# Loading the adjacency in quarters and moving the key folding between two layers

## What was changed

The adjacency comes in four DMAs, each with a semaphore of its own, and VectorE and TensorE take each quarter as it lands; each quarter's column sums go to a bank of their own, and VectorE adds the four. The loads for the folding are issued by ScalarE after its part of the scaling. The folding is split: eight matmuls after the first layer, eight after the second, each half copied out by ScalarE in the same gap. `wqpk_sb` gets a buffer of its own. ScalarE takes a root of `eps` at its start. VectorE scales two of the four blocks.

```diff
--- before.py
+++ after.py
@@ -117,7 +117,7 @@
         diags = sb("diags", [P, 2, PE_ROWS, P])
         flat = diags[:, :, :, :].rearrange("p j k n -> p (j k n)")
         hid_relu = flat[:, 0:2 * CHUNKS * SEQ].rearrange("p (j c n) -> p j c n", j=2, c=CHUNKS)
-        wqpk_sb = flat[0:DIM_KEY, 0:2 * HEADS * P]
+        wqpk_sb = sb("wqpk_sb", [DIM_KEY, 2 * HEADS * P])
         keys_sb = sb("keys_sb", [DIM_KEY, 2 * HEADS * P])
         gnn_out = sb("gnn_out", [P, (BATCH * TILES + 1) * P])
 
@@ -191,7 +191,8 @@
 
 
 
-        adj_in, small_in, fold_in, attn_w_in = sem("adj_in"), sem("small_in"), sem("fold_in"), sem("attn_w_in")
+        adj_in = [sem(f"adj_in{m}") for m in range(TILES)]
+        small_in, fold_in, attn_w_in = sem("small_in"), sem("fold_in"), sem("attn_w_in")
         consts_made, mask_made, memsets_made = sem("consts_made"), sem("mask_made"), sem("memsets_made")
 
         adj_plus_i, col_sums, degree_made, degree_root, dinv_made = (
@@ -248,7 +249,8 @@
 
         @block.sync
         def _(sp):
-            sp.dma_start(adj_sb, adj.rearrange("(m p) n -> p m n", p=P)).then_inc(adj_in, 16)
+            for m in range(TILES):
+                sp.dma_start(adj_sb[:, m, :], adj[m * P:(m + 1) * P, :]).then_inc(adj_in[m], 16)
             sp.dma_start(vec_sb[:, :], vecs).then_inc(small_in, 16)
             sp.dma_start(w1_sb[:, :], w1t).then_inc(small_in, 16)
             sp.dma_start(w2_sb[:, :, :], w2t).then_inc(small_in, 16)
@@ -344,15 +346,15 @@
         @block.scalar
         def _(act):
 
-            def make_fold():
-                act.dma_start(wqpk_sb, wqpk_t).then_inc(fold_in, 16)
+            def load_fold():
+                act.dma_start(wqpk_sb[:, :], wqpk_t).then_inc(fold_in, 16)
                 act.dma_start(keys_sb[:, :], keys_t).then_inc(fold_in, 16)
 
-            def evacuate_fold():
-                act.wait_ge(fold_mm, 1)
-                for i in range(4):
+            def evacuate_fold(part):
+                act.wait_ge(fold_mm, part + 1)
+                for i in range(2 * part, 2 * part + 2):
                     last = nc.scalar.activation(
-                        fold[:, 2 * i:2 * i + 2, :, :].rearrange("p h s k -> p (h s k)"), bank[4 + i][:, :], ACT.Copy)
+                        fold[:, 2 * i:2 * i + 2, :, :].rearrange("p h s k -> p (h s k)"), bank[i][:, :], ACT.Copy)
                 last.then_inc(fold_made, 1)
 
             def prepare_adjacency():
@@ -360,9 +362,10 @@
                 act.activation(root[:, :], degree[:, :], ACT.Sqrt).then_inc(degree_root, 1)
 
                 act.wait_ge(dinv_made, 1)
-                for m in range(TILES):
+                for m in range(TILES // 2):
                     act.activation(adj_sb[:, m, :], adj_sb[:, m, :], ACT.Copy,
                                    scale=dinv[:, m:m + 1]).then_inc(adj_scaled, 1)
+                load_fold()
                 ln_root(0, 0)
 
                 for m in range(TILES):
@@ -390,6 +393,7 @@
             def second_layer():
                 act.wait_ge(bn1_var, 1)
                 act.activation(h_std[:, :], h_mv[:, :, 1], ACT.Sqrt, bias=eps[:, :]).then_inc(bn1_std, 1)
+                evacuate_fold(0)
                 act.wait_ge(bn1_made, 1)
                 with act.Fori(0, BATCH // 2) as b2_:
                     for j in range(2):
@@ -433,9 +437,8 @@
                         act.sem_inc(act_gate, 1)
                         fetch_rows(act, u % HEADS, first, count)
 
-            make_fold()
-            evacuate_fold()
             act.wait_ge(memsets_made, 3)
+            act.activation(o_std[:, :], eps[:, :], ACT.Sqrt)
             prepare_adjacency()
             ln_root(1, 1)
             act.wait_ge(small_in, 48)
@@ -446,6 +449,7 @@
 
             act.wait_ge(bn2_made, 1)
             front_y(0)
+            evacuate_fold(1)
             front_root(0)
             front_x2_t(0, 0)
             copy_scores(0, 0)
@@ -504,21 +508,21 @@
         def _(pe):
             mm = nc.tensor.matmul
 
-            def make_fold():
+            def make_fold(part):
                 pe.wait_ge(fold_in, 32)
-                for i in range(2 * HEADS):
+                for i in range(part * HEADS, (part + 1) * HEADS):
                     cols = slice(i * P, (i + 1) * P)
-                    last = mm(bank[4 + i // 4][:, (i % 4) * P:(i % 4 + 1) * P], wqpk_sb[:, cols], keys_sb[:, cols],
+                    last = mm(bank[i // 4][:, (i % 4) * P:(i % 4 + 1) * P], wqpk_sb[:, cols], keys_sb[:, cols],
                               start=True, stop=True)
                 last.then_inc(fold_mm, 1)
 
             def prepare_adjacency():
-                pe.wait_ge(adj_plus_i, 1)
-                for n in range(TILES):
-                    for m in range(TILES):
-                        last = mm(bank[0][:, n:n + 1], adj_sb[:, m, n * P:(n + 1) * P], ones[:, :],
-                                  start=(m == 0), stop=(m == TILES - 1))
-                last.then_inc(col_sums, 1)
+                for m in range(TILES):
+                    pe.wait_ge(adj_plus_i, m + 1)
+                    for n in range(TILES):
+                        last = mm(bank[m][:, n:n + 1], adj_sb[:, m, n * P:(n + 1) * P], ones[:, :],
+                                  start=True, stop=True)
+                    last.then_inc(col_sums, 1)
                 pe.wait_ge(adj_scaled, TILES)
                 for m in range(TILES):
                     for n in range(TILES):
@@ -529,7 +533,6 @@
             def first_layer():
                 pe.wait_ge(adj_t_made, TILES)
                 pe.wait_ge(small_in, 48)
-                pe.wait_ge(fold_made, 1)
 
                 def aggregate(n, j):
                     pe.wait_ge(x_norm_made, n + 3)
@@ -582,14 +585,17 @@
                     pe.wait_ge(late_column_made, late_count(t, h))
                     nc.tensor.transpose(ps_late, late_column[:, :], ident[:, :]).then_inc(late_turned, 1)
 
-            make_fold()
             pe.wait_ge(memsets_made, 3)
             pe.wait_ge(consts_made, 2)
             prepare_adjacency()
             first_layer()
+            pe.wait_ge(h1_made, BATCH)
+            make_fold(0)
             second_layer()
+            make_fold(1)
             front_turn_y(0)
             front_turn_x2(0)
+            pe.wait_ge(fold_made, 2)
             pe.wait_ge(front_done, 1)
             for u in range(SCORES_AHEAD):
                 if u > 0:
@@ -677,26 +683,33 @@
             own = Chain(dve, dve_own)
 
             def degrees():
-                dve.wait_ge(adj_in, 16)
                 dve.wait_ge(consts_made, 2)
                 for m in range(TILES):
+                    dve.wait_ge(adj_in[m], 16)
                     part = adj_sb[:, m, m * P:(m + 1) * P]
-                    own.add(v.tensor_tensor(out=part, in0=part, in1=ident[:, :], op=ALU.add))
-                own.wait()
-                v.reduce_sum(row_sum[:, :], adj_sb, axis=AX.X).then_inc(adj_plus_i, 1)
-                for m in range(TILES):
-                    own.add(v.tensor_tensor(out=diag_tmp[:, m, :], in0=adj_sb[:, m, m * P:(m + 1) * P],
-                                            in1=ident[:, :], op=ALU.mult))
+                    v.tensor_tensor(out=part, in0=part, in1=ident[:, :], op=ALU.add).then_inc(adj_plus_i, 1)
+                    dve.wait_ge(adj_plus_i, m + 1)
+                    own.add(v.reduce_sum(row_sum[:, m:m + 1], adj_sb[:, m, :], axis=AX.X))
+                    own.add(v.tensor_tensor(out=diag_tmp[:, m, :], in0=part, in1=ident[:, :], op=ALU.mult))
                 own.wait()
                 own.add(v.reduce_sum(diag_sum[:, :], diag_tmp, axis=AX.X))
                 own.wait()
                 own.add(v.tensor_tensor(out=row_sum[:, :], in0=row_sum[:, :], in1=diag_sum[:, :], op=ALU.subtract))
-                own.wait()
-                dve.wait_ge(col_sums, 1)
-                v.tensor_tensor(out=degree[:, :], in0=bank[0][:, 0:TILES], in1=row_sum[:, :],
+                for m in range(TILES - 1):
+                    own.wait()
+                    dve.wait_ge(col_sums, m + 1)
+                    own.add(v.tensor_tensor(out=row_sum[:, :], in0=bank[m][:, 0:TILES], in1=row_sum[:, :],
+                                            op=ALU.add))
+                own.wait()
+                dve.wait_ge(col_sums, TILES)
+                v.tensor_tensor(out=degree[:, :], in0=bank[TILES - 1][:, 0:TILES], in1=row_sum[:, :],
                                 op=ALU.add).then_inc(degree_made, 1)
                 dve.wait_ge(degree_root, 1)
                 v.reciprocal(dinv[:, :], root[:, :]).then_inc(dinv_made, 1)
+                dve.wait_ge(dinv_made, 1)
+                for m in range(TILES // 2, TILES):
+                    v.tensor_scalar(adj_sb[:, m, :], adj_sb[:, m, :], dinv[:, m:m + 1], None,
+                                    ALU.mult).then_inc(adj_scaled, 1)
 
             def layer_norm(n, b2_, j):
 
```

## The computation

```python
def gnn(features, A, W1, b1, g1, be1, W2, b2, g2, be2):
    A_norm = A + eye(n)
    deg = sum(A_norm, axis=0) + sum(A_norm, axis=1) - diagonal(A_norm)
    dinv = rsqrt(deg)
    A_hat = A_norm * dinv[:, None] * dinv[None, :]
    agg = einsum('nm,bmd->bnd', A_hat, features).reshape(-1, d)
    h = relu(batchnorm(agg @ W1.T + b1, g1, be1))      # statistics over all rows
    return batchnorm(h @ W2.T + b2, g2, be2)

def ffn(x, ...):                                       # 8 heads
    q = (x @ Wq) * DIM ** -0.5
    qp = (x @ Wq_pk).reshape(b, n, 2, HEADS, 64)       # two half queries of each head
    sim = einsum('bnphd,pkhd->pbnhk', qp, pk_keys)     # 128 half keys
    # top 16 of each half, top 16 of their sums: 16 rows of 16384, with softmax weights
    k, v = weighted sums of the 16 picked rows of keys_table and of values_table
    return causal_attention(q, k, v) @ Wo

x = x + gnn(layernorm(x), adj, ...)
x = x + ffn(layernorm(x), ...)
```

## Baseline

| what | value |
|---|---|
| time, median of 3 runs | 10143.44 us (10140.73 to 10144.58) |
| the profiled execution: its own time / its span | 10142.58 us / 10140.5 us |
| GpSimd: indirect DMAs of line 338 | 7936, 947 ns each, 7515.0 us busy; first one of the loop at 185.47 us |
| share of GpSimd in the chain that ended last | 73% (issue 24%) |
| load of the adjacency (1024 KB), issue to landing | 11.5 us |
| loads of x (256 KB each), issue to landing | 2.7 us |
| ScalarE's four copies of the folded keys (line 354) | 2.06 us in all |
| first matmul of the first layer (line 537) starts | 35.20 us |
| mean granted TensorE clock, 0 to 36 us / 160 to 230 us | 1.00 / 0.63 |

### Its profile

How to read it: one execution, slowest core, us unless ns; L and a number is a source line. 1 busy time by engine, 2 the same in 40 slices (tenths; PEclk the granted TensorE clock), 3 DMA queues, 4 the chain that set the end, 5 groups by cost and what they waited for, 6 DMA issues and landing times.

```text
span 10140.5 us, 159994 instructions
## 1 busy us (share of the span) xinstructions
PE 5109.8 (50%) x18400; PEld 3823.4 (38%) x18400; DVE 7117.2 (70%) x32144; ACT 1806.0 (18%) x5568; POOL 7516.2 (74%) x7945
## 2 busy tenths in 40 slices
PE   6554454554545445454444445445454454554545
PEld 3333343333333333333333333333333343433333
DVE  5776767767667667677677677676776776767767
ACT  3111111111111111111111111111111111111111
POOL 2777777777777777777777777777777777777776
PEclk8776766767767677676777777677677676767767
DMA  2333333333333333333333333333333333333333
GB/s 59 111 110 110 110 110 110 110 111 110 110 110 110 111 110 110 110 110 110 110 110 110 110 110 110 110 110 110 110 110 110 110 111 110 110 110 110 110 110 102
DMA packets 476317, 1101.30 MB, mean 109 GB/s; under 512 B 162352, under 2 KB 220336, under 8 KB 475056
## 3 DMA queue, kind: packets, MB, share of 16 engines
q0 software_dynamic: 380928, 1040.70, 35.9%
q1 hardware_dynamic: 73616, 38.31, 1.5%
q10 hardware_dynamic: 20640, 11.58, 0.5%
HBM read 1085.74 MB, written 4.19 MB: 107 GB/s over the span
## 4 chain that ended last, share of the span: by engine, by line
POOL 73%; issue 24%; PE 1%; DVE 1%; ACTq 0%; POOLq 0%; ACT 0%; DMA 0%; DVEq 0%
POOL big L338 73%; PE bank L537 0%; ACTq L243 0%; PE bank L564 0%; PE bank L548 0%; POOLq L332 0%; PE bank L607 0%; DMA big<-table,row_index 0%; DMA keys_sb<-keys_t 0%; POOLq L335 0%; POOLq L333 0%; PE bank L511 0%; ACT big L386 0%; PE bank L519 0%; DVE h_stats L726 0%
## 5 line engine op out<-in xcount | busy, mean ns | idle before, releaser
L338 POOL DMA_INDIRECT big<-table,row_index x7936 | 7515.0, 947 | 2604.0 <-issue 2602.1
L607 PE MATMUL bank<-big,diags 128*128 128x256 f32 x8192 | 3123.5, 547 | 3861.0 <-DMA big<-table,row_index 3758.1
L607 PEld LDWEIGHTS bank<-big,diags 128*128 128x128 f32 x8192 | 2227.5, 286 | 4556.3 <-issue 3398.7
L867 DVE SCALAR_TENSOR_TENSOR bank<-big,weight,bank 128x256 f32<-128x256 f32 x3072 | 1504.5, 490 | 107.9
L947 DVE TENSOR_TENSOR bank<-bank,causal 128x128 f32<-128x128 f32 x512 | 152.3, 297 | 1323.7 <-PE bank L617 1323.3
L485 ACT ACTIVATE probs_t<-bank 128x512 f32<-128x512 f32 (+3 forms) x512 | 223.5, 437 | 4207.2 <-PE bank L632 3522.5
L473 ACT ACTIVATE probs<-bank,neg_max 128x512 f32<-128x512 f32 (+3 forms) x512 | 269.7, 527 | 2381.2 <-issue 1987.6
L852 DVE TENSOR_TENSOR diags<-bank,weight 128x1024 f32<-128x1024 f32 x513 | 619.7, 1208 | 53.7 <-issue 53.7
L648 PE MATMUL bank<-probs_t,v_store 128*128 128x128 f32 x2560 | 439.3, 309 | 254.2 <-ACT probs_t L485 254.1
L648 PEld LDWEIGHTS bank<-probs_t,v_store 128*128 128x128 f32 x2560 | 419.6, 221 | 329.2 <-ACT probs_t L485 298.0
L632 PE MATMUL bank<-ident,probs 128*128 128x128 f32 x1280 | 277.2, 322 | 492.8 <-DVE probs L942 492.6
(11 more groups left out here) (125 smaller groups left out, 7763.1 us busy)
## 6 DMA issues: line engine op xcount, KB each, us to landing
big<-table SPq DMA_DIRECT2D x22528, 1.0 KB
big<-table ACTq DMA_DIRECT2D x10240, 1.0 KB
big<-table,row_index POOLq DMA_INDIRECT x7936, 2.9
x_in<-x SPq DMA_DIRECT2D x67, 64.0 KB
v_store<-x SPq DMA_DIRECT2D x16, 256.0 KB, 2.7
out<-result SPq DMA_DIRECT2D x64, 64.0 KB
k_store<-adj SPq DMA_DIRECT2D x1, 1024.0 KB, 11.5
diags<-wqpk_t ACTq DMA_DIRECT2D x1, 512.0 KB, 8.1
```

Source lines behind the costliest of these rows:

```text
L338: pool.indirect_dma_start(out=rows[:, h % RING, k, :], out_offset=None, in_=table, in_offset=bass.IndirectOffsetOnAxis(ap=row_index[:, h, ...
L607: mm(ps_kv[:, 0:2 * P], diags[:, c % 2, k, :], rows[:, (c % HEADS) % RING, DVE_ROWS + k, :], start=(k == 0), stop=False)
L867: own.add(v.scalar_tensor_tensor(out=ps_part[:, 0:2 * P], in0=rows[:, r, k, :], scalar=weight[:, h, k:k + 1], in1=ps_part[:, 0:2 * P], op0 ...
```

## On the chip

| | before | after |
|---|---|---|
| time, median of 22 runs | 10142.31 us (10139.98 to 10146.42) | 10127.23 us (10123.06 to 10129.35) |
| first aggregation matmul starts | 35.20 us | 17.50 us |
| its first 16 matmul instructions take | 7.13 us | 9.53 us |
| first gather starts | 185.47 us | 169.79 us |
| from the first gather to the end of the span | 9955.0 us | 9954.6 us |

A forecast was written before the change was run, and what follows sets the result against it. The prediction took GpSimd's 7936 row gathers, which the change leaves alone, to bound the kernel. An opening gain of 17.4 us less 0.8 and 0.5 us made 16 us, for 10127.5 us, range 10120 to 10136.

The forecast's parts named there:

- The way to be slower that was named: In the gather loop: moved buffers and code add 5 ns per gather, 40 us back, for 10167 us; slower given chance 0.03.
- the table load: In the opening: 1.28 us, to go ahead of the degree and off the chain.
- shared scaling: In the opening: two engines share the scaling of 2.57 us, saving about 1.3 us.
- The opening: Before the first gather: folding leaves the chain, column sums start earlier, table load moves, scaling is shared; gain about 17.4 us.
- The column sums: In the opening: first quarter there at about 4 us, sums end at about 11.2 us instead of 26.05, saving 14.8.
- The cost between the layers: Between first and second layer: half the folding, 3.6 us, and two copies hold ScalarE until 135.7 us; 0.8 us lost.
- The cost behind the second layer: After the second layer: TensorE's idle time just holds the other 3.6 us of folding; 0.5 us allowed for lower granted clock.
- The forecast that this stays within 0.2%: Whole kernel: 16 us gained, 0.16%, under the 0.2% that counts as faster; chance 0.83 the same, 0.14 faster.

## Afterwards

### Why the total was right and two of its terms were not

The forecast was 10127.5 us, by a gain of 17.4 us in the opening, less 0.8 us in the gap between the layers and 0.5 us behind the second layer. Measured were 10127.23 us. That these agree to 0.3 us is luck in part: the forecast was taken off a median of 3 runs, 10143.44 us, where 22 runs gave 10142.31, so that the gain in time is 15.1 us for 16 forecast. In the profiled executions the first gather came 15.68 us earlier, and that is nearly the whole effect: from the first of the loop's 7936 gathers to the end it took 9955.0 us before and 9954.6 us after. The way to be slower that was named, 5 ns more on each gather by moved buffers and code, did not show. The main cause is that the folding left TensorE's opening: with the folding alone put back to the start, and the rest of the change kept, the first gather came at 180.25 us instead of 169.79, so the move is worth 10.46 of the 15.68 us. The other 5.22 us, which remain with the folding at the start, are the folding's own earlier start as its keys land 2.33 us sooner, the table load of 1.28 us that left the chain, 1.22 us of shared scaling, and about 0.3 us behind the opening.

- **The opening: right, by its parts too.** The first aggregation matmul started at 17.50 instead of 35.20 us, 17.70 us earlier for 17.4 forecast. The column sums ended 15.1 us earlier (forecast 14.8), the table load of 1.28 us moved to 0.75 us and off the chain, and the shared scaling saved 1.22 us (forecast 1.3). The split between quarters and folding was not forecast. With the folding moved but the adjacency in one DMA again, the column sums started 3.12 us later and the first gather came 2.44 us later.
- **The cost between the layers: wrong in size, 0.8 us forecast and none measured.** The forecast took 0.45 us for a folding matmul from the opening of the kernel before, where eight take 3.6 us. In the gap they took 2.05 us, behind the busy first layer and at a granted clock of 1.00. They were done at 117.25 us, ahead of the root that ScalarE makes at 117.75; the copies ended at 119.02 us, as VectorE was finishing the batch norm (118.83 us), and from the last first-layer store to the first ReLU it was 5.21 us before and after. The chain of waits of the kernel after does run through those copies, but a piece in the chain is a cost only where the milestones around it move.
- **The cost behind the second layer: 0.5 us forecast, about 0.1 measured.** The allowance was made for a lower granted clock; but the eight matmuls took 2.05 us there too, with a granted clock of 1.00. They ended at 154.16 us, and TensorE's next work, a transpose, starts at 156.50 us, behind the activation that it needs. From the first activation of that stage to the first gather it was 13.78 us before and 13.84 after.
- **Missed: 2.4 us given back at the first aggregation.** The forecast carried the opening's gain to the end one for one, as if all behind it kept its length. The first 16 matmul instructions of the first layer took 9.53 us instead of 7.13. They started every 0.85 us until about 22 us and every 0.43 us after that: TensorE was still at the lower of its two clock levels (1.2 against 2.4 GHz); in the kernel before it was at the upper one from the first of the 16 on. That 0.85 us is the lower level shows in the second layer of the kernel after: its first matmuls, of the same 128x512 shape, start every 0.85 us at a granted clock of 0.50, and every 0.43 us from 125 us on, at 1.00. What the change removed ahead of the aggregation is 7.2 us of folding matmuls. With ten further matmuls placed in TensorE's waits and the transfers left as they were, the aggregation began at the same time (17.54 us), the 16 took 7.13 us and the first gather came 2.41 us earlier; with the folding at the start they took 7.13 us too. The rival was that the loads for the folding, which now run through those microseconds, slow the matmuls. With these loads moved to 105 us and the DMA engines all but idle from 18 to 20 us (share 0.02), the pace was the same 0.85 us, so it falls.

The Trainium skill, in "TensorE: Matmul & The Clock Gate", "Part 1: The HAM clock gate", says of the slow level that it is the default state and that "activity releases the throttle". The runs agree: the 16 took 9.53, 9.09 and 9.02 us in the three kernels that had only the column sums and the transposes ahead of them (the changed one, with the adjacency in one DMA, with late loads), and 7.13 us in the three that had the folding or the filling matmuls as well.

The sum therefore came out right by errors that cancelled: 1.3 us of costs that were not there (or nearly), and 2.4 us of a cost that was not seen. A further 0.5 us is the first layer's remainder, which took 86.85 us from its first projection to the last store, and 87.38 before. Most of it lies in the layer's loop, one round of which takes 11.82 us instead of 11.90; 0.08 us less of a round is VectorE's issue time between its two kinds of statistics. No run looked for the cause.

| term | forecast us | measured us |
|---|---|---|
| opening, to the first aggregation | -17.4 | -17.70 |
| first 16 aggregation matmuls | 0 | +2.41 |
| rest of the first layer | 0 | -0.53 |
| gap between the layers | +0.8 | 0.00 |
| second layer and the stage to the first gather | +0.5 | +0.14 |
| sum | -16.1 | -15.68 |

The forecast that this stays within 0.2% held: even 17.7 us would have been 0.17% of a time of which the gather loop is 98%.

### What to carry to other kernels

Work that is moved out of an engine's program takes its side effects along: here TensorE was at its upper clock level at the first aggregation only with the removed matmuls, or others in their place, ahead of it, and a seventh of the opening's gain was paid back in the next stage. Price a moved instruction by rows of the place that it goes to, not of the place that it comes from (2.05 against 3.6 us for the same eight matmuls). And check a sum by milestones stage by stage even where the total fits, as two errors may cancel in it.

### What the runs showed of the hardware

- The granted clock in the profile reads 1.00 both while the matmuls start every 0.85 us and while they start every 0.43 us. Two stretches of one us each of the kernel after (stretch, us, busy us and instructions of PE, PEld, DVE, ACT, POOL, then the granted clock, the DMA share, GB/s):

```profile
18.00:19.00 1.00, 1.00 (x2) 0.34 (x2) 1.00 (x4) 0.00 (x0) 0.00 (x0) 1.00 0.84 127
23.00:24.00 1.00, 1.00 (x4) 0.51 (x3) 0.00 (x0) 0.36 (x1) 0.00 (x0) 1.00 0.00 0
```

  Later in the same trace the granted clock does follow the pace. No matmul ran from 117.25 to 120.67 us, and the second layer then began (first the stretches in the same form, then weight loads from them):

```profile
121.00:122.00 1.00, 1.00 (x2) 0.48 (x2) 0.00 (x0) 1.00 (x2) 0.00 (x0) 0.50 0.00 0
...
125.00:126.00 1.00, 1.00 (x4) 0.32 (x2) 0.85 (x2) 1.00 (x2) 0.00 (x0) 1.00 0.00 0
```

```profile
121.69 0.34 PEld L567 LDWEIGHTS bank<-diags,w_sb 128*128 128x128 f32 x1 [0.52 <-issue]
122.54 0.34 PEld L567 LDWEIGHTS bank<-diags,w_sb 128*128 128x128 f32 x1 [0.52 <-issue]
...
124.94 0.19 PEld L567 LDWEIGHTS bank<-diags,w_sb 128*128 128x128 f32 x1 [0.35 <-issue]
125.37 0.19 PEld L567 LDWEIGHTS bank<-diags,w_sb 128*128 128x128 f32 x1 [0.24 <-issue]
```

  So in the openings of these traces the level has to be read from the spacing of equal matmuls; the mean of 1.00 for the opening of the kernel before does not say that its matmuls ran at the upper level. The Trainium skill, in "TensorE: Matmul & The Clock Gate", "Seeing it yourself", warns that the recorded clock events can be unreliable; the opening of this trace agrees, with 1.00 at a pace of 0.85 us.
- A busy TensorE need not be at the upper level: in the kernel before, the 16 folding matmuls in the opening ran 7.19 us without a gap at 0.45 us each, against 0.26 us each in the gap between the layers of the kernel after. The buffer of `wqpk_sb`, which the change moved, is not the reason: with the new buffer and the folding at the start, the 16 took 7.19 us again.
